# A token tower on one core: the quantised second matrix of a tile two steps later, its weights prepared in pieces

**Profiler page.** One profiled execution on the slowest core, in us unless ns is written; L12 is line 12 of the kernel. 1 busy time (PEld: TensorE's weight loads), 2 busy tenths in 40 slices (PEclk: granted clock), 3 DMA queues, 4 the chain that ended last, 5 costly groups with the idle time before them and its releaser, 6 DMA issues.

```text
span 421.4 us, 7720 instructions
## 1 busy us (share of the span) xinstructions
PE 391.3 (93%) x1984; PEld 308.3 (73%) x1984; DVE 372.1 (88%) x977; ACT 333.1 (79%) x722; POOL 347.5 (82%) x365
## 2 busy tenths in 40 slices
PE   0498799999999999999999999999999999999964
PEld 0366577787777777787777877778777877778743
DVE  4695798999999999999999999999999999999893
ACT  4967888888888888888888888888888888888851
POOL 6468598899889998899989999899988899896660
PEclk9998999999999999999999999999999999999997
DMA  7611132333332333323333333323323232331112
GB/s 226 204 43 37 26 100 82 86 92 102 89 91 78 101 103 86 93 78 102 88 91 96 84 102 84 97 80 98 95 87 100 77 103 92 88 98 54 51 51 77
DMA packets 18436, 38.03 MB, mean 90 GB/s; under 512 B 3416, under 2 KB 4440, under 8 KB 18392
## 3 DMA queue, kind: packets, MB, share of 16 engines
q0 software_dynamic: 7168, 17.31, 17.6%
q1 hardware_dynamic: 11088, 19.96, 12.6%
q10 hardware_dynamic: 136, 0.26, 0.2%
HBM read 20.74 MB, written 16.78 MB: 89 GB/s over the span
## 4 chain that ended last, share of the span: by engine, by line
PE 88%; DVE 4%; DMA 2%; issue 1%; ACT 1%; SPq 1%; POOL 1%; DVEq 0%; POOLq 0%
PE y_ps L385 41%; PE ffn_ps L390 14%; PE ffn_ps L392 14%; PE ht_ps L427 7%; PE lora_ps L450 4%; PE qt_ps L441 4%; PE ht_ps L457 3%; DMA wd_in<-in_L_attn_delta_W_dram 2%; PE ffn_ps L380 1%; PE lora_ps L399 1%; DVE h L544 1%; DVE h L548 1%; SPq L200 1%; DVE wf_lo L608 1%; DVE h L626 0%
## 5 line engine op out<-in xcount | busy, mean ns | idle before, releaser
L390 PE MATMUL ffn_ps<-wf_hi,q_t 128*128 128x512 f32 x256 | 102.8, 402 | 3.6 <-DVE wf_lo L608 2.3
L392 PE MATMUL ffn_ps<-wf_lo,q_t 128*128 128x512 f32 x256 | 102.0, 398 | 0.0
L348 ACT ACTIVATE ffn_ps<-ffn_ps,ratio 128x512 f32<-128x512 f32 x128 | 79.0, 660 | 4.5 <-PE ffn_ps L392 4.5
L238 POOL DMA_INDIRECT base<-_L_tok_embed_weight_dram,ids x64 | 64.9, 1014 | 19.4 <-issue 19.4
L263 POOL TENSOR_TENSOR q<-lifted,raster 128x512 bf16<-128x512 f32 x64 | 74.9, 1170 | 5.0
L259 POOL TENSOR_TENSOR lifted<-v,raster 128x512 f32<-128x512 f32 x64 | 74.4, 1163 | 5.0 <-DVE raster L599 4.6
L342 ACT ACTIVATE lo_t<-ht_ps 128x512 fp32r<-128x512 f32 x64 | 38.4, 600 | 49.8 <-PE ht_ps L457 49.8
L231 POOL DMA_INDIRECT a_rows<-in_L_tok_lora_A_dram,ids x64 | 65.9, 1029 | 12.5 <-issue 9.3
L385 PE MATMUL y_ps<-wa_lo,hi_t 128*128 128x512 f32 x256 | 75.4, 416 | 0.0
L385 PE MATMUL y_ps<-wa_hi,hi_t 128*128 128x512 f32 x256 | 72.9, 407 | 0.8 <-DVE h L617 0.8
L254 POOL TENSOR_TENSOR rstd<-var,minus_half 128x2 f32<-128x2 f32 (+1 forms) x67 | 54.6, 815 | 19.4 <-DVE var L572 18.6
(11 more groups left out here) (71 smaller groups left out, 691.0 us busy)
## 6 DMA issues: line engine op xcount, KB each, us to landing
out<-h SPq DMA_DIRECT2D x64, 256.0 KB, 2.0
wf_in<-in_L_ffn_weight_dram SPq DMA_DIRECT2D x4, 256.0 KB, 5.0
wa_in<-in_L_attn_W_dram SPq DMA_DIRECT2D x4, 256.0 KB, 6.9
wd_in<-in_L_attn_delta_W_dram SPq DMA_DIRECT2D x4, 256.0 KB, 8.2
a_rows<-in_L_tok_lora_A_dram,ids POOLq DMA_INDIRECT x64, 3.2
base<-_L_tok_embed_weight_dram,ids POOLq DMA_INDIRECT x64, 3.8
lora_b<-in_L_tok_lora_B_dram ACTq DMA_DIRECT2D x1, 256.0 KB
ids_raw<-in_x_dram SPq DMA_DIRECT2D x1, 32.0 KB, 1.7
```

The lines of the kernel that those rows point to most:

```text
L238: pool.indirect_dma_start(base[t % 4][:], None, embed, bass.IndirectOffsetOnAxis(ap=ids[:, t:t + 1], axis=0))\
L348: act.activation(ffn_ps[t % 2][s][:], ffn_ps[t % 2][s][:], ACT.Copy, scale=ratio[t % 2][:, s:s + 1])\
L390: pe.matmul(ffn_ps[t % 2][s][:], q_t[t % 2][:, b, :], wf_hi[:, b, :], start=not last, stop=False, skip_group_check=True)
L392: return pe.matmul(ffn_ps[t % 2][s][:], q_t[t % 2][:, b, :], wf_lo[:, b, :], start=False, stop=last, skip_group_check=True)
```

**Old kernel.**

| what | value |
|---|---|
| median of 3 runs | 422.78 us (422.42 to 422.87) |
| profiled execution, its own time | 423.17 us |
| its span | 421.4 us |
| mean granted TensorE clock | 0.989 |
| PE busy (share of the span) | 391.3 us (93%) |
| VectorE, ScalarE, GpSimd busy | 372.1 (88%), 333.1 (79%), 347.5 us (82%) |

**Computes.**

```python
def reference(x, embed_weight, lora_A, lora_B, W, target_W, delta_W, weight):
    # x: 16 x 512 token numbers, tables of 8000 rows, D = 512, rank 16
    h = embed_weight[x] + einsum('bsr,rd->bsd', lora_A[x], lora_B) * 2.0
    h = h + einsum('bsi,oi->bso', layernorm(h), W + delta_W)
    n = layernorm(h)
    # per block of 128 elements: s = max|block| / 448, q = fp8_e4m3(block / s), q * s
    return h + quant_dequant(n) @ quant_dequant(weight).T
```

**Change tried.** The second matrix of a tile, with its turn, its scaling and its add, comes two steps later (LAG = 2): step i now does the turn and first half of tile i-4, the second half of tile i-5 and the add of tile i-6, and the program has two more steps at its end. The buffers that live across it grow (h1 from 6 to 8, q, ratio and xscale from 2 to 4). The 16 transposes of the second weights are spread over steps 1 (4), 2 (8) and 3 (4); wf_hi and wf_lo are made two columns of blocks at a time, on ScalarE in steps 3 and 4 and on VectorE ahead of steps 4 and 5. In the early even steps the turn of the low-rank rows (turn_a) follows the first part of attention, where it stood at the end of the step before. In the steps behind the last attention the second half of the older tile precedes the first half of the newer.

```diff
-H1 = 6
+
+LAG = 2
+H1 = 6 + LAG
+DEEP = 2 + LAG
...
-        ratio = [sb(f"ratio{u}", [P, 2]) for u in range(2)]
+        ratio = [sb(f"ratio{u}", [P, 2]) for u in range(DEEP)]
         v = sb("v", [P, D])
         power = sb("power", [P, D])
         raster = sb("raster", [P, D], BF16)
         lifted = sb("lifted", [P, D])
-        q = [sb(f"q{u}", [P, D], BF16) for u in range(2)]
-        xscale = [sb(f"xscale{u}", [P, 2]) for u in range(2)]
+        q = [sb(f"q{u}", [P, D], BF16) for u in range(DEEP)]
+        xscale = [sb(f"xscale{u}", [P, 2]) for u in range(DEEP)]
...
-        turn_ps = [ffn_ps[c // 2][c % 2] for c in range(KC)]
+        turn_ps = [ffn_ps[c % 2][c // 2] for c in range(KC)]
...
-        FIRST, LAST = -5, TILES + 3
+        FIRST, LAST = -5, TILES + 3 + LAG
+
+
+
+        FFN_ORDER = [*range(0, KC, 2), *range(1, KC, 2)]
...
-                    wait(pool, qt_turned, t - 1)
-                    pool.tensor_tensor(q[t % 2][:], lifted[:], raster[:], ALU.add).then_inc(q_ready, 1)
+                    wait(pool, qt_turned, t + 1 - DEEP)
+                    pool.tensor_tensor(q[t % DEEP][:], lifted[:], raster[:], ALU.add).then_inc(q_ready, 1)
...
+            def split_weight(places):
+                for n in places:
+                    c = FFN_ORDER[n]
+                    act.wait_ge(wf_turned, n + 1)
+                    act.activation(wf_hi[:, c, :], turn_ps[c][:], ACT.Copy).then_inc(wf_hi_ready, 1)
...
-                if i % 2 == 0 and exists(i + 2):
+                if i % 2 == 0 and exists(i + 2) and not 0 <= i <= 2 + LAG:
...
+                if i % 2 == 0 and exists(i + 2) and 0 <= i <= 2 + LAG:
+                    pr = (i + 2) // 2
+                    wait(act, at_turned, pr + 1)
+                    wait(act, at_ready, pr)
+                    act.activation(a_hi[:], lora_ps[:, 0:P], ACT.Copy).then_inc(ahi_ready, 1)
...
-                t = i - 2
+                t = i - 2 - LAG
...
                 if i == 1:
                     scale_weight(range(1, 3))
                 if i == 2:
-                    for c in range(KC):
-                        act.wait_ge(wf_turned, c + 1)
-                        act.activation(wf_hi[:, c, :], turn_ps[c][:], ACT.Copy).then_inc(wf_hi_ready, 1)
+                    scale_weight(range(3, KC))
+                if i == 4:
+                    split_weight(range(KC // 2, KC))
...
+                if i == 3:
+                    split_weight(range(KC // 2))
...
-                if i == 2:
-                    scale_weight(range(3, KC))
...
-            def turn_second():
-                pe.wait_ge(wf_deq_ready, KC)
-                for c in range(KC):
-                    pe.wait_ge(wa_lo_ready, c + 1)
-                    for o in range(KC):
+            def turn_second(chunks):
+                for o in chunks:
+                    pe.wait_ge(wf_deq_ready, o + 1)
+                    for c in FFN_ORDER:
                         last = turn(wf_deq, o, c)
-                    last.then_inc(wf_turned, 1)
+                        if o == KC - 1:
+                            last.then_inc(wf_turned, 1)
+
+            def first_blocks(t):
+                if exists(t):
+
+                    if t < 2:
+                        pe.wait_ge(wf_lo_ready, (t + 1) * KC // 2)
+                    wait(pe, qt_ready, t + 1)
+
+                    wait(pe, out_ready, t - 1)
+                    second(t, 0, 0, False).then_inc(first_ready[0], 1)
+                    second(t, 1, 2, False).then_inc(first_ready[1], 1)
+
+            def last_blocks(t):
+                if exists(t):
+                    for s in range(2):
+                        wait(pe, scaled[s], t + 1)
+                        second(t, s, 2 * s + 1, True).then_inc(both_ready[s], 1)
 
             def step(i):
                 if exists(i):
@@ -414,10 +451,11 @@
 
                     wait(pe, h1_ready, i)
                     attention(i, 0)
-                if i == 0:
-                    turn_a(1)
-                if i == 2:
-                    turn_second()
+
+                if i % 2 == 0 and 0 <= i <= 2 + LAG:
+                    turn_a((i + 2) // 2)
+                if i == 3:
+                    turn_second(range(3, KC))
...
+                if i == 1:
+                    turn_second(range(1))
+                if i == 2:
+                    turn_second(range(1, 3))
+
+
+                if i < TILES:
+                    first_blocks(i - 2 - LAG)
+                last_blocks(i - 3 - LAG)
+                if i >= TILES:
+                    first_blocks(i - 2 - LAG)
+                if i % 2 == 1 and exists(i + 3) and (i == -3 or i >= 2 + LAG):
                     turn_a((i + 3) // 2)
...
+            def split_weight(places):
+                for n in places:
+                    c = FFN_ORDER[n]
+                    dve.wait_ge(wf_hi_ready, n + 1)
+                    dve.scalar_tensor_tensor(out=wf_lo[:, c, :], in0=turn_ps[c][:], scalar=1.0,
+                                             in1=wf_hi[:, c, :].bitcast(F32), op0=ALU.mult, op1=ALU.subtract)\
+                       .then_inc(wf_lo_ready, 1)
+
             def step(i):
-                t = i - 4
+                t = i - 4 - LAG
...
-                    wait(dve, scaled[1], t - 1)
-                    dve.tensor_tensor(ratio[t % 2][:], bmax[t % 4][:, 0:KC:2], binv[:, 1:KC:2], ALU.mult)\
+                    wait(dve, scaled[1], t + 1 - DEEP)
+                    dve.tensor_tensor(ratio[t % DEEP][:], bmax[t % 4][:, 0:KC:2], binv[:, 1:KC:2], ALU.mult)\
...
-                if i == 2:
-                    for c in range(KC):
-                        dve.wait_ge(wf_hi_ready, c + 1)
-                        dve.scalar_tensor_tensor(out=wf_lo[:, c, :], in0=turn_ps[c][:], scalar=1.0,
-                                                 in1=wf_hi[:, c, :].bitcast(F32), op0=ALU.mult, op1=ALU.subtract)\
-                           .then_inc(wf_lo_ready, 1)
+                if i == 1:
+                    round_weight(range(3, KC))
...
-                if i == 1:
-                    round_weight(range(3, KC))
+                if i == 4:
+                    split_weight(range(KC // 2))
+                if i == 5:
+                    split_weight(range(KC // 2, KC))
```

More of the change, by code:

```diff
@@ L200, in _ @@
                     sp.dma_start(dst[:, o, :], src[o * P:(o + 1) * P, :]).then_inc(attn_landed[o], 16)
-            for t in range(TILES):
-                sp.wait_ge(out_ready, t + 1)
-                sp.dma_start(out_dram[:, bass.ds(t, 1), :], h1[t % H1][:].unsqueeze(1)).then_inc(stored[t % H1], 16)
+            for i in range(FIRST, LAST + 1):
+                t = i - 4 - LAG
+                if exists(t):
+                    sp.wait_ge(out_ready, t + 1)
+                    sp.dma_start(out_dram[:, bass.ds(t, 1), :], h1[t % H1][:].unsqueeze(1)).then_inc(stored[t % H1], 16)
             for u in range(H1):
@@ L347, in step @@
                         wait(act, ratio_ready, t + 1)
-                        act.activation(ffn_ps[t % 2][s][:], ffn_ps[t % 2][s][:], ACT.Copy, scale=ratio[t % 2][:, s:s + 1])\
+                        act.activation(ffn_ps[t % 2][s][:], ffn_ps[t % 2][s][:], ACT.Copy, scale=ratio[t % DEEP][:, s:s + 1])\
                            .then_inc(scaled[s], 1)
@@ L399, in turn_a @@
                 pe.transpose(lora_ps[:, 0:P], a_rep[:].rearrange("p s r -> p (s r)"), ident[:]).then_inc(at_turned, 1)
-            def turn_second():
-                pe.wait_ge(wf_deq_ready, KC)
-                for c in range(KC):
-                    pe.wait_ge(wa_lo_ready, c + 1)
-                    for o in range(KC):
-                        last = turn(wf_deq, o, c)
-                    last.then_inc(wf_turned, 1)
+            def turn_second(chunks):
+                for o in chunks:
+                    pe.wait_ge(wf_deq_ready, o + 1)
+                    for c in FFN_ORDER:
+                        last = turn(wf_deq, o, c)
+                        if o == KC - 1:
[9 more added lines that the diff above has]
+            def last_blocks(t):
+                if exists(t):
+                    for s in range(2):
+                        wait(pe, scaled[s], t + 1)
+                        second(t, s, 2 * s + 1, True).then_inc(both_ready[s], 1)
             def step(i):
@@ L440, in step @@
                         cs = slice(c * P, (c + 1) * P)
-                        last = pe.matmul(qt_ps[:, cs], q[t % 2][:, cs], ident_b[:], start=True, stop=True)
+                        last = pe.matmul(qt_ps[:, cs], q[t % DEEP][:, cs], ident_b[:], start=True, stop=True)
                     last.then_inc(qt_turned, 1)
@@ L543, in step @@
                     wait(dve, both_ready[0], t + 1)
-                    dve.scalar_tensor_tensor(out=h1[t % H1][:], in0=ffn_ps[t % 2][0][:], scalar=xscale[t % 2][:, 0:1],
+                    dve.scalar_tensor_tensor(out=h1[t % H1][:], in0=ffn_ps[t % 2][0][:], scalar=xscale[t % DEEP][:, 0:1],
```

(4 more changed lines are left out.)

**Effect.** Change in run time: -1.1%.

The changed kernel takes 417.80 us where the kernel before takes 422.76, a ratio of 0.9891 with a 95% interval of 0.9862 to 0.992. Ratios here leave out slow executions (one of four of the changed kernel and two of six in its second timing, at 424.2 to 425.1 us, and one with the old order at the end, at 427.9), and they can differ by up to 0.2% from the quotient of the two times printed beside them. The profiled execution has a span of 415.8 us against 421.4.

What follows compares the result with a forecast made beforehand. TensorE was taken to bound the kernel from tile 3 on, at 5.94 us a step. The start's -5.7 us and the split's 1.0 net -4.7; the end's +0.2 makes -4.5, 422.8 to 418.3 us, range 416.6 to 420.8.

Steps and rivals of the forecast that it cites:

- charge of 1.0 us: Steps 4 and 5: ScalarE and VectorE pay for the weight split beside full steps, costing 1.0 us.
- a step that was to stay as it was: Step 1 at the start: taken at its old 5.69 us, the model for sizing steps 2 and 3.
- The start: Up to tile 4's attention: no second matrix in steps 2 and 3, transposes fill waits; 5.7 us earlier.
- The sizes of steps 2 and 3: Early steps: about 5.7 us each, as h1 needs the single y_ps and GpSimd's work fills nearly a step.
- The end: Behind the last attention: two more second matrices, partly filling waits there; net +0.2 us.
- Three rounds of 2.75 us: End: three tiles ahead of tile 63 each loop through q_t, first pair and two scalings, 2.75 us with handovers.
- 3.9 us were forecast: End of tile 63's q_t to last add: 3.9 us instead of 6.5, tile 62's work gone ahead, clock kept.
- The way to the other side: Rival: steps 2 and 3 6.5 us each, split 2.5, end 2.8 at lower clock; 423.9 us; slower given 0.04.

**Why the prediction came out right, and where its reasons missed.**

The forecast was 418.3 us in a range of 416.6 to 420.8, and 417.8 us was measured. The main cause of the gain of 1.1% is not the lag of two steps by itself. It is that the preparation of the second matrix's weights (16 transposes and the split into wf_hi and wf_lo) no longer stands in one piece right ahead of its first use, and that in the end the older tile's half goes before the newer tile's. With the preparation put back in one piece into the step of its first use, lag and new order kept, the kernel took 1.0003 (0.9979 to 1.0028) of the time before: the whole gain was gone, in a kernel that still pays for the lag at its end. Without the lag, the pieces and the early low-rank turns took the kernel from 0.9972 (0.9951 to 0.9994), with the new order alone, to 0.9927 (0.9902 to 0.9951). With only the old order put back it took 0.9967 (0.9952 to 0.9982).

The lag is one way to take the preparation off the path, and the pieces with the early turns of the low-rank rows behind the attention are another. With the lag taken out and the rest kept, the kernel took that 0.9927, beside 0.9917 (0.9891 to 0.9943) for the whole change on the same chip, and with the lag kept and the pieces put together two steps ahead of the first use it took 0.993 (0.9907 to 0.9954). The lag alone took 1.0036 (1.0018 to 1.0054). In the profiled executions the lag gives 2.5 to 3.9 us between the attentions of tiles 0 and 63 and takes 1.6 to 3.3 at the end; the wide bounds come from the clock, which fell in some of the executions compared.

That 417.8 us came within 0.5 us of the forecast is in part luck. A charge of 1.0 us was not paid and 0.8 us of an earlier start is not a gain of the change, while a step that was to stay as it was grew by 0.8 us and two other terms missed by 0.2 us each.

- **The start, forecast at -5.7 us by tile 4's attention.** It was -5.34 us (52.11 to 46.77). The size held. The reason given was that steps 2 and 3 carry no second matrix while the transposes fill waits. That is shown for the four transposes of step 1, which stand ahead of a wait of 2.11 us. By the runs, of the 5.2 us gained between the attentions of tiles 0 and 63 the lag alone gives 2.5; the early turns of the low-rank rows, which the forecast did not mention, add 1.0, and the pieces 1.7. The forecast also took the 3.46 us of transposes as their cost. 1.5 us of it was the lower clock, since the same 16 transposes took 1.97 us in the run with the new order alone; but there the clock fell later (0.60 from 44 to 46 us and 0.55 to 48) and slowed the matmuls behind them, so that tile 4's attention still came 16.85 us behind tile 2's instead of 17.15.
- **The sizes of steps 2 and 3, forecast at 5.7 us each.** They were 6.43 and 5.17, a sum of 11.6 against 11.4. The clock fell in step 2 and was full again in step 3, which agrees with step 2 being the longer. The windows of the changed kernel show it (stretch, length, busy us and instructions of PE, PEld, DVE, ACT, POOL, granted clock, DMA share, GB/s):

```profile
35.00:40.00 5.00, 4.83 (x17) 4.01 (x18) 3.42 (x12) 3.96 (x11) 3.71 (x5) 0.66 0.22 52
40.00:45.00 5.00, 5.00 (x31) 4.20 (x30) 4.05 (x12) 3.23 (x7) 4.45 (x5) 1.00 0.06 7
```

- **A step that was left as it was grew.** The forecast counted step 1 at 5.69 us; it took 6.48, because the rounding of the last quarter of the weights moved to the place right ahead of h1, for which the next attention waits. The timeline shows what it met there:

```profile
32.28 1.53 POOL L268 TENSOR_TENSOR lifted<-v,raster 128x512 f32<-128x512 f32 x1 [1.34 <-DVE raster L641]
...
32.83 1.53 DVE L571 TENSOR_TENSOR wf_q<-wf_raster,wf_t 128x512 f32<-128x512 bf16 x1
...
33.89 1.48 POOL L272 TENSOR_TENSOR q<-lifted,raster 128x512 bf16<-128x512 f32 x1
34.28 0.74 DVE L655 SCALAR_TENSOR_TENSOR h<-y_ps,rstd,h 128x512 f32<-128x512 f32 x1
```

  VectorE's wf_q took 1.53 us beside GpSimd's two operations, and 0.69 us at its old place; GpSimd's took 1.53 and 1.48 instead of 1.16 us. With the rounding at the old place, in the run with the weights in one piece in step 2, step 1 took 5.23 us; with it at the new place and the weights in one piece in step 4, 6.49. So the new place costs some 1.2 us. The Trainium skill ("GPSIMD Engine Reference", section 8, Key points) says that GpSimd shares its SBUF interfaces with VectorE and contends with VectorE instructions that read two SBUF inputs; the stretched operations agree with that, though no run separates it from another cause.
- **The charge of 1.0 us for the split in steps 4 and 5.** The forecast put the split beside full steps. This step failed: steps 4 and 5 took 11.49 us after and 11.82 before (52.11 to 63.93), so nothing was paid, and at tile 6's attention the gain was 5.67 us. Step 4 is not full. It has only the first half of tile 0's second matrix, since there is no older tile, 4 matmuls of 128x512 ahead of the next attention instead of 8, and it took 5.39 us; step 5, which is full, took 6.10 us against the 5.89 of the middle, so that the split cost at most 0.2 us there.
- **An earlier start that was not forecast.** Tile 0's attention starts 0.76 us earlier, ahead of any step that the change makes shorter. This varies between executions: from 22.11 to 23.48 us over the ten that were profiled, 22.46 and 22.94 in two of one kernel, 22.29 and 23.01 in the changed kernel and in the one that differs from it only in the last steps. It comes with the moment at which the transposes and matmuls at the start become fast: four 128x128 transposes at about 20 us took 1.12 us in the kernel before and 0.66 in the changed one. It varies as much without the change, so it is not counted as a gain.
- **The end, forecast at +0.2 us.** It was +0.36 (21.82 to 22.18). The q_t of tile 63 was to come 2.8 us later against the last attention and came 3.2 later (15.02 against 11.79). Three rounds of 2.75 us were counted; they took 2.55, 3.62 and 2.59. The long one holds a wait that the count left out, for the add of tile 59, which VectorE made only behind the quantisation of tile 63:

```profile
402.07 0.42 DVE L641 TENSOR_SCALAR raster<-power 128x512 bf16<-128x512 f32 x1
402.40 0.75 DVE L586 SCALAR_TENSOR_TENSOR h<-ffn_ps,xscale,h 128x512 f32<-128x512 f32 x1
...
403.25 0.75 DVE L590 SCALAR_TENSOR_TENSOR h<-ffn_ps,xscale,h 128x512 f32<-128x512 f32 x1
...
404.15 0.48 PE L410 MATMUL ffn_ps<-wf_hi,q_t 128*128 128x512 f32 x1 [0.85 <-DVE h L590]
```

  From the end of tile 63's q_t to the end of the last add, 3.9 us were forecast and 3.97 measured (6.5 before, with the last add's end at 418.43 and not at 418.33 us as the forecast has it; the 6.5 is right). That the older tile's half and add go ahead, and that the clock holds, were the reasons given, and both are seen: the new order alone on the kernel before gave 4.0 us at the full clock, and the order with the clock fallen (the kernel without the lag, second execution) gave 5.1. So about 1.1 us of this term hangs on the clock. With the old order put back the end took 25.11 us. All six profiled executions with the lag kept the full clock to the last matmul, and two of the four without it; no run shows why.
- **The way to the other side, 423.9 us.** It had steps 2 and 3 at 6.5 us each, the split at 2.5 us, and an end that pays 2.8 us in full at the lower clock. It did not come about: steps 2 and 3 took 11.6 us together and not 13, the split cost nothing like 2.5 us, and the extra matmuls at the end ran at a granted clock of 1.00 (396 to 412 us). But its warning that the end pays for the lag is what the runs found; the order at the end is what paid it back.

**What to carry to other kernels.**

A deeper software pipeline moves work from its start to its end: count both, since here, with the lag alone, 2.5 us gained at the start were worth nothing once the end had paid 3.3. Judge the parts of such a change by runs with each part alone and with each part left out, because two parts can do the same work: here either the lag or the pieces kept most of the gain. What does pay is to take one-off preparation away from the place right ahead of its first use (there, in one piece, it took the whole gain), and, behind the last tile's main work, to finish the older tile before starting the newer one. An operation moved to "any time before" should not stand right ahead of the one that the next step waits for.

**What the runs showed of the hardware.**

Where TensorE's clock falls differs between executions of one kernel. Without the lag one execution kept the full clock from 28 to 60 us and from 396 to 414 us, past its last matmul; the other had a granted clock of 0.72 from 22 to 28 and from 42 to 48 us and 0.66 from 408 to 413, and its span was 2.6 us longer (418.6 against 416.0). A profile of each kernel is therefore not enough for differences of one or two microseconds at the start or the end. A granted clock of 0.50, as from 44 to 46 us in the run with the lag alone, is 1.2 GHz, the lower of the two levels; values between 0.50 and 1.00 are means of a window that holds both. At the very start the granted clock reads 1.00 while the matmuls are slow: in the kernel before four 128x512 matmuls took 1.91 us at 23.05 and 1.17 at 29.27. The Trainium skill ("TensorE: Matmul & The Clock Gate", section What's actually happening) says that the number of slow matmuls at the start varies from run to run of one kernel; the two executions without the lag agree, in which the first four matmuls of attention took 1.09 and 1.68 us.
